# Six category products a unit in place of eight, in the last four units of a history-attention kernel

### Which function is being tuned?

```python
u = user_table[uid]
cur = jnp.concatenate([mat_table[mid], cat_table[cat]], axis=1)
hist = jnp.concatenate([mat_table[historical_mid], cat_table[historical_cat]], axis=2)
...
comb = jnp.concatenate([cur_e, hist, cur_e - hist, cur_e * hist], axis=2)
h = jax.nn.sigmoid(comb @ lau_w1 + lau_b1)
h = jax.nn.sigmoid(h @ lau_w2 + lau_b2)
aw = (h @ lau_w3 + lau_b3)[..., 0]
masked = jnp.where(mask == 1, aw, jnp.asarray(NEG, aw.dtype))
scores = jax.nn.softmax(masked, axis=-1) * maskf
lau = jnp.einsum('bt,bte->be', scores, hist)
hsum = jnp.einsum('bt,bte->be', maskf, hist)
hmean = hsum / jnp.sum(maskf, axis=1, keepdims=True)
x = jnp.concatenate([u, cur, lau, hmean], axis=-1)
...
return x @ mlp_w3 + mlp_b3
```

### What was edited?

For the units from 28 on, the number of tiles by product in the four quarters goes from (2, 2, 2, 2) to (1, 1, 2, 2). GpSimd gathers the two others' `cat` half, and the count that TensorE waits for is added up over the ring slot's earlier turns. The other places take the count from `products()`.

```diff
+LATE = 28
...
 SORTED = Plan(units=S, halves=1, tiles=(range(0, 4), range(4, 7), range(7, 10), range(10, 13)),
-              by_product=(2, 2, 2, 2), windows=firsts(WIDTHS), peel=S, ring=4, pairs=2)
+              by_product=(2, 2, 2, 2), late=(1, 1, 2, 2), windows=firsts(WIDTHS), peel=S, ring=4, pairs=2)
...
+    def products(self):
+
+        late = self.plan.late is not None and self.n >= LATE
+        return (self.plan.late if late else self.plan.by_product)[self.a]
+
+    def arrived(self):
+
+        tiles = 2 * len(self.plan.tiles[self.a])
+        if self.plan.late is None:
+            return (self.turn + 1) * 16 * (tiles - self.products())
+        turns = [At(self.plan, 0, j) for j in range(4 * self.slot + self.a, self.j + 1, 4 * self.plan.ring)]
+        return sum(16 * (tiles - t.products()) for t in turns)
...
                 for a in range(4):
+                    count = At(plan, base, 4 * j + a).products()
                     for u in plan.tiles[a]:
                         gather(pool, hist[:, t.slot, u, 0:E], mat_table, idx_ring[:, t.slot, 0, u:u + 1],
                                gathered[t.slot][a])
-                        if u >= plan.tiles[a].stop - plan.by_product[a]:
+                        if u >= plan.tiles[a].stop - count:
                             continue
...
-                    wait(pe, gathered[z.slot][z.a], (z.turn + 1) * arrivals(plan, z.a))
+                    wait(pe, gathered[z.slot][z.a], z.arrived())
...
-                    for u in range(plan.by_product[t.a]):
+                    for u in range(t.products()):
```

More of the change, by code:

```diff
@@ L44 @@
 WIDTHS = [[126, 114, 112, 110], [91, 95, 96, 96], [97, 101, 102, 103], [102, 106, 106, 107]]
-Plan = namedtuple("Plan", "units halves tiles by_product windows peel ring pairs")
+Plan = namedtuple("Plan", "units halves tiles by_product late windows peel ring pairs")
 def firsts(widths):
@@ L53 @@
 SORTED = Plan(units=S, halves=1, tiles=(range(0, 4), range(4, 7), range(7, 10), range(10, 13)),
-              by_product=(2, 2, 2, 2), windows=firsts(WIDTHS), peel=S, ring=4, pairs=2)
+              by_product=(2, 2, 2, 2), late=(1, 1, 2, 2), windows=firsts(WIDTHS), peel=S, ring=4, pairs=2)
 GENERAL = Plan(units=2 * S, halves=2, tiles=tuple(range(4 * a, 4 * a + 4) for a in range(4)),
-               by_product=(1, 2, 2, 2), windows=firsts([[P] * G] * 4), peel=4, ring=2, pairs=1)
+               by_product=(1, 2, 2, 2), late=None, windows=firsts([[P] * G] * 4), peel=4, ring=2, pairs=1)
 MOST = max(SORTED.by_product)
@@ L371, in hist_pair @@
             return hist_t_all[:, 0:size].rearrange("p (k g w) -> p k g w", k=plan.pairs, g=G)
-        def arrivals(plan, a):
-            return 16 * (2 * len(plan.tiles[a]) - plan.by_product[a])
         def walk(eng, plan, tick, then=None):
@@ L410, in tick @@
             def tick(t):
-                count = plan.by_product[t.a]
+                count = t.products()
                 wait(sp, one_hot_ready, t.q - LOADS + 1)
@@ L1122, in tick @@
                 if z.within:
-                    count, last = plan.by_product[z.a], plan.tiles[z.a].stop
+                    count, last = z.products(), plan.tiles[z.a].stop
                     wait(dve, cats_done, z.q + 1)
```

### Where does the old version spend its time?

The page is one execution under the profiler, slowest core; times in us unless marked ns, Lnnn a source line. Parts: engine busy times, 40 slices in busy tenths (PEclk is TensorE's granted clock), DMA queues, the critical chain, the costliest instruction groups (busy, mean ns, idle before and its releaser), DMA issues. The chain is left out here.

```text
span 859.7 us, 20721 instructions
## 1 busy us (share of the span) xinstructions
PE 799.0 (93%) x7403; PEld 636.1 (74%) x7403; DVE 629.3 (73%) x2149; ACT 443.0 (52%) x1458; POOL 581.3 (68%) x662
## 2 busy tenths in 40 slices
PE   3678999999999999999999999999999999999781
PEld 2266777788888888888888888888888888888331
DVE  8579999857777777777777777777777777776251
ACT  4116455535655565555555555556555655565320
POOL 6377777777777777777777777777777777770001
PEclk9879999999999999999999999999999999999985
DMA  7142334234334333333343343333433333330000
GB/s 179 14 57 36 37 35 37 37 41 40 38 38 40 40 39 38 40 39 40 37 40 40 38 41 38 39 39 40 36 41 41 39 38 39 37 27 4 1 0 0
DMA packets 45594, 32.62 MB, mean 38 GB/s; under 512 B 17965, under 2 KB 35245, under 8 KB 45485
## 3 DMA queue, kind: packets, MB, share of 16 engines
q0 software_dynamic: 18944, 19.31, 26.7%
q1 hardware_dynamic: 26397, 11.50, 5.5%
q10 hardware_dynamic: 144, 0.41, 0.2%
HBM read 31.07 MB, written 0.11 MB: 36 GB/s over the span
## 5 line engine op out<-in xcount | busy, mean ns | idle before, releaser
L484 POOL DMA_INDIRECT hist<-in_L_rec_mat_table,idx_ring x416 | 401.3, 965 | 140.0 <-issue 126.2
L858 ACT ACTIVATE t<-ps_z,z_bias 128x102 f32<-128x102 f32 (+12 forms) x1024 | 258.5, 364 | 202.9 <-PE ps_z L629 202.9
L629 PE MATMUL ps_z<-hist_t,w_row 128*128 128x102 f32 (+12 forms) x2048 | 251.5, 276 | 4.0 <-issue 3.8
L629 PEld LDWEIGHTS ps_z<-hist_t,w_row 128*128 128x128 f32 x2048 | 239.4, 192 | 6.1 <-issue 6.1
L1142 DVE TENSOR_SCALAR one_hot<-cat_rows,cat_id 125x256 bf16<-125x256 f16 x1024 | 217.0, 300 | 5.6 <-DMA cat_rows<-cat_slots 5.6
L1175 DVE SCALAR_TENSOR_TENSOR w_row<-w_raw,cur_t,ps_z 128x256 f32<-128x256 f32 x512 | 207.9, 466 | 0.0
L685 PEld LDWEIGHTS ps_hist<-cat_part,one_hot 125*128 125x128 bf16 x2048 | 174.9, 100 | 44.5 <-issue 39.6
L671 PE MATMUL ps_z<-t,w_sb 128*128 128x403 f32 (+3 forms) x512 | 203.4, 520 | 0.0
L685 PE MATMUL ps_hist<-cat_part,one_hot 125*128 125x192 bf16 x2048 | 192.4, 247 | 3.4 <-ACT hist_t L869 3.1
L484 POOL DMA_INDIRECT hist<-in_L_rec_cat_table,idx_ring x160 | 156.0, 975 | 48.7 <-issue 48.7
L1127 DVE TENSOR_REDUCE hist<-ps_hist 128x128 f32<-128x384 f32 x128 | 71.3, 557 | 112.5 <-PE ps_hist L685 111.1
(11 more groups left out here) (169 smaller groups left out, 402.2 us busy)
## 6 DMA issues: line engine op xcount, KB each, us to landing
cat_rows<-cat_slots SPq DMA_DIRECT2D x128, 62.5 KB
hist<-in_L_rec_mat_table,idx_ring POOLq DMA_INDIRECT x416
hist<-in_L_rec_cat_table,idx_ring POOLq DMA_INDIRECT x160
mw<-in_L_rec_mlp_w SPq DMA_DIRECT2D x1, 768.0 KB
w_raw<-in_L_rec_lau_w SPq DMA_DIRECT2D x1, 512.0 KB, 5.8
mw<-in_L_rec_mlp_w SPq DMA_DIRECT2D x1, 512.0 KB
tok_raw<-in_r_mask ACTq DMA_DIRECT2D x1, 400.0 KB, 3.3
tok_raw<-in_r_historical_mid SPq DMA_DIRECT2D x1, 400.0 KB, 4.4
```

The source lines that it names most:

```text
L484: pool.indirect_dma_start(dst, None, table[:, :], bass.IndirectOffsetOnAxis(idx, axis=0)).then_inc(done, 16)
L629: last = pe.matmul(ps_z1[0][m][:, at:at + width], w_row[:, z.two, g, m * P:(m + 1) * P], hist_t[:, z.pair, g, first:first + width], start= ...
L858: last = act.activation(t1[:, z.two, m, at:at + width], ps_z1[0][m][:, at:at + width], ACT.Tanh, scale=0.5, bias=z1_bias[:, m, bass.ds(z.r ...
```

### How long did it take before?

| | |
|---|---|
| median of three runs | 861.0 us (858.58 to 861.95) |
| the profiled execution's own time | 861.52 us |
| its span in the trace | 859.7 us |
| TensorE (PE) busy | 799.0 us, 93% |
| GpSimd (POOL) busy | 581.3 us, 68% |
| VectorE (DVE) busy | 629.3 us, 73% |
| ScalarE (ACT) busy | 443.0 us, 52% |
| L685, the products: 2048 matmuls | 192.4 us busy, 247 ns each |
| L484, gathers of `mat` and `cat`: 416 and 160 | 401.3 and 156.0 us busy |

### What was expected?

The prediction took TensorE to bound the last units: 861.0 us less 5.3 us of removed products, plus a few tenths of new waits, gave 856.0 us, with a range of 854.0 to 859.5.

### Faster or slower?

The edit hardly moved the run time (-0.35%).

| | before | after |
|---|---|---|
| median (14 runs of each) | 860.16 us (858.32 to 864.81) | 857.25 us (855.41 to 860.02) |
| ratio, 95% interval | | 0.9965 [0.9951, 0.998] |
| the profiled execution's own time | 861.52 us | 860.02 us |
| its span | 859.7 us | 858.2 us |

The changed kernel is faster by 0.35%, about 3.0 us, with an interval from 1.7 to 4.2 us.

The account below looks back on a forecast made before the run.

Parts of the forecast that it names:

- TensorE bounds the last units, and what leaves its queue leaves the end: Last units: TensorE busy for all of 750 to 775 us, so products removed there shorten the kernel.
- The forecast of 5.3 us: Units from 28 on: eight tiles of products removed, 0.66 us of TensorE time each, 5.3 us together.
- The time behind the units: Tail after the last units: claimed to move forward whole.
- A few tenths for `w_row` in each first quarter: First quarters: `w_row`'s margin before its matmuls falls from 0.76 to 0.1 us, so a few tenths may be lost.
- VectorE's comparisons: One_hot comparisons on VectorE: half of eight would go, but VectorE isn't the limit.
- The extra gathers just fit: Last unit's second quarter: gathers end about 773.8 us, transposes start about 776.5, leaving 2.7 us for landing.
- the time from a gather to its landing: Last unit's gathers: rows land about 2 us after the gather ends, an estimate from nearly idle DMA engines.
- Slower by late rows: Last two units: rows land 5 us or more late, TensorE waits, about 862 us; slower had chance 0.05.
- a fall of over 0.5%: Whole kernel: faster by over 0.5% had chance 0.6, against 0.35 for within 0.5%.

### Why was the prediction right in its mechanism and somewhat too hopeful in size?

**The main cause.** The change takes 5.1 us of products from a TensorE that bounds the last units, and gives part of it back because GpSimd, with eight gathers more, reaches the last unit too late. With the products cut and none of the extra gathers made, the kernel took 0.9946 of the time before, 4.6 us less; the changed kernel took 0.9965, 3.0 us less. The intervals of the two, [0.9928, 0.9965] and [0.9951, 0.998], still meet, so the size of the return rests on the traces. There TensorE's transposes gained 5.09 us between the last quarters of units 27 and 31 without the extra gathers, and 2.66 in the changed kernel, whose TensorE sat idle for 1.04 and 1.25 us in the last unit, released both times by a gather.

**TensorE bounds the last units, and what leaves its queue leaves the end: right.** The forecast of 5.3 us was eight tiles at 0.66; the traces have 0.66 for a second quarter and 0.61 for a first one, 5.09 in all. The time behind the units moved forward whole in this pair of traces: 67.2 us from the last unit's last transposes to the end in both.

**A few tenths for `w_row` in each first quarter: near enough.** The forecast left 0.1 us between VectorE's `w_row` and the matmuls that use it. After the change `w_row` ends at 770.60 us (769.04 and 1.56), and the matmuls start at 770.70. No wait is recorded there; first quarters save 0.05 us less than second ones. VectorE's comparisons did not halve with their width: eight of them span 1.35 us in place of 1.62 in such a quarter.

**The extra gathers just fit: this is the step that failed.** The prediction had the last unit's gathers land just before TensorE asks for them; in the changed kernel's trace TensorE lost 2.43 us to them. Two numbers in the step were off.

The first is the time from a gather to its landing. The prediction took 2 us behind the end of the gather instruction, from how little the DMA engines did after the last one. The trace has 3.3 us from the instruction's start for a gather of `mat`, 2.3 to 2.4 from its end. This alone would not have broken the fit: the second quarter's last gather ended at 763.55 us before, so eight gathers later at about 773.5 and not 773.8, which makes up for most of it. The Trainium skill, "Perfetto Trace Analysis", section "DMA Instruction — SWDGE (GPSIMD)", says that the profiled end of such an instruction is the moment when its descriptors are written, not when the data has moved. The trace agrees: 0.94 us of instruction, 3.3 to the landing. The Trainium skill, "DMA: Bandwidth & Descriptors", section "Anatomy of one DMA — SWDGE (gpsimd) path", gives about 2.0 us fixed plus the bytes over 436 GB/s for a DMA; for the 32 KB of one gather (128 rows of 64 float32) that is 2.1 us as an estimate. The 3.3 us of this trace, counted from the instruction's start, are more, and the measurement decides.

The second matters more. GpSimd's lead is here the time from its first gather of unit 28, the first changed unit, to TensorE's last transposes of unit 27. The prediction read it from one execution, as if it belonged to the kernel. From about 155 us on to unit 28 no engine holds GpSimd back by more than 0.3 us and TensorE doesn't wait for its gathers, so each runs at its own pace, and the lead that they reach unit 28 with differs between executions: 13.5 to 20.8 us in six profiled ones that had asked for the same work up to there. Most of that spread is older: at unit 8, about 230 us into the run, the same six leads were 11.3 to 17.0 us, and they grew by 1.3 to 4.3 us from there to unit 28. Most gathers take 0.94 us, but the kernel before had 27 that took 1.06 or more, the changed one 35.

With the 17.79 us of the execution that the prediction read, the gathers would indeed have fitted: the changed kernel's lead was 14.72 us, 3.07 shorter, and its loss 2.43. So a rule for the loss in the last unit is 2.43 us, less what the lead is over 14.72, plus the time of gathers added ahead (less that of gathers left out), and not under zero. The six leads (17.79, 14.72, 20.82, 13.54, 17.05 and 14.01 us) give 0, 2.4, 0, 3.6, 0.1 and 3.1 us for the changed kernel, 1.5 on the mean. This is an estimate; 5.1 less 1.5 is 3.6, inside the measured 1.7 to 4.2.

**It is lateness, not the gathers' traffic.** With only the last unit's two extra gathers left out, and six kept, the kernel took 0.9947 of the time before, the same as with all eight left out. The interval of that, [0.9929, 0.9964], still holds the 0.996 of a fixed cost for each gather, so this too rests on the traces. In the changed kernel's trace the whole 2.43 us were lost ahead of the last unit's first two transposes (1.11 and 1.32), none of it in the three units before, which had six of the eight gathers. With the last unit's two left out 1.21 us were lost, at a lead of 13.54; the rule above gives 1.1. With the eight gathers added to the kernel before, whose TensorE comes later, TensorE's transposes lost nothing from unit 27 to 31 (0.00 us), and the ratio was 1.001 [0.9995, 1.0026]. With four further gathers ahead of the last unit, in the changed kernel, the whole gain was gone: 1.0008 [0.9995, 1.002]. In that trace the loss in the last unit was 5.28 us. By the rule, a lead of 17.05 and 5.0 us of added gathers make 5.1.

**Slower by late rows: the named way was the real one, at half its size.** The prediction's strongest way to a slower kernel was that the rows land 5 us or more behind the extra gathers, so that TensorE waits and the saving is eaten up. It is the mechanism that acted, but it took about a third to a half of the gain, and the forecast gave a fall of over 0.5% more weight than it deserved: the fall was 0.35%.

That 857.25 us lie inside the forecast range says little for this step: the range of 854.0 to 859.5 us had room for a loss of nothing and for one of 3.6 us alike.

What stays open: why some gathers take longer than others and in which executions, what sets the lead in the first 230 us, and how the loss is spread over the launches that were not traced.

### What carries over to other kernels?

When work moves from the bounding engine to one that runs ahead of it, the saving is real only as far as the other engine's lead lasts, so compare the lead at the last consumer with the added work, counted to the landing of the data and not to the end of the instruction. A lead between two engines that run free of each other is no constant of the kernel: one trace shows one draw of it, here 13.5 to 20.8 us, and a plan that fits one draw with 0.6 us to spare loses on others. Tell apart a cost of lateness from a cost of traffic by leaving out only the last pieces: where that gives as much as leaving out all, clear of the noise, it was lateness. Where the times are too close, as here, the trace shows where the waits stand.

### What did the runs show of the hardware?

A gather of 128 rows of the large table (`mat`) has landed 3.3 us after its instruction starts, one of the table of 1000 rows (`cat`) after 2.5 us (medians of the changed kernel), while the next instruction starts after 1.25. Why the two differ was not tried.

With four gathers more, TensorE sat idle 3.47 us before the transposes at 775.66 us, and the granted clock then fell from 1.00 to 0.50 (778 to 780 us), from 2.4 to 1.2 GHz: eight products took 1.47 us in place of 0.83. The waits of 1.04 and 1.25 us in the changed kernel left it at 1.00. The slow stretch probably cost little there: the next quarter's last gather started at 778.64 us, which puts its landing at about 781.9 by the 3.3 us (an estimate), and its transposes started at 782.18.

The time behind the units isn't the same in each execution. TensorE sat idle for 3.95 us ahead of the MLP's first 16 matmuls of 128 rows in all six traces, and the granted clock was below 1.00 for a part of them: in the kernel before it was 0.54 from 816 to 820 us and 0.61 to 824, and they took 10.19 us; with four more gathers it was 0.72 and 0.85, and they took 8.83. From the last unit's last transposes to the end it was 67.2 us in the first and 64.1 in the second, whose execution was the fastest of its 12 (858.98 us) although its last unit came 0.50 us later than before. The time of a single launch therefore says little about what happened in the units; marks inside the traces say it.
